# Moving norm statistics, a residual sum and half of a routing norm between engines and steps of a decoder layer

**Trace summary.** The page is one execution under the profiler, slowest core; times in us unless marked ns, Lnnn a source line. Parts: engine busy times, 40 slices in busy tenths (PEclk is TensorE's granted clock), DMA queues, the critical chain, the costliest instruction groups (busy, mean ns, idle before and its releaser), DMA issues. The chain is left out here.

```text
span 1582.4 us, 31581 instructions
## 1 busy us (share of the span) xinstructions
PE 1427.2 (90%) x10070; PEld 1004.8 (63%) x10071; DVE 978.9 (62%) x2241; ACT 798.8 (50%) x1641; POOL 683.3 (43%) x724
## 2 busy tenths in 40 slices
PE   3799999999968989978999999999962999999997
PEld 2455655556537878865555555555432888888886
DVE  3677677776716768747877777777622444444443
ACT  1266565655634556533665665666531444444443
POOL 4345454444213435344556666656431233333333
PEclk9799999999989999988999999999975999999999
DMA  7533332333123666544334444444576233333331
GB/s 130 162 95 95 102 103 82 93 97 102 58 62 110 218 202 214 197 159 129 94 103 135 127 137 131 142 125 130 185 286 222 49 52 51 54 52 53 54 52 30
DMA packets 182150, 184.87 MB, mean 117 GB/s; under 512 B 49425, under 2 KB 160401, under 8 KB 181009
## 3 DMA queue, kind: packets, MB, share of 16 engines
q1 hardware_dynamic: 158752, 148.43, 31.3%
q0 software_dynamic: 13296, 17.09, 6.3%
q10 hardware_dynamic: 9984, 17.85, 3.4%
HBM read 109.92 MB, written 74.26 MB: 116 GB/s over the span
## 5 line engine op out<-in xcount | busy, mean ns | idle before, releaser
L1017 DVE TENSOR_REDUCE self_maxes<-self_row 128x1 f32<-128x384 f32 (+3 forms) x352 | 214.2, 638 | 95.4 <-PE self_row L519 94.4
L1017 DVE TENSOR_REDUCE ffn_maxes<-ffn_row 128x1 f32<-128x384 f32 (+3 forms) x352 | 216.2, 636 | 84.9 <-PE ffn_row L519 83.6
L696 ACT ACTIVATE ffn_probs<-ffn_key 128x512 f32<-128x512 f32 (+1 forms) x352 | 186.3, 558 | 95.0 <-PE ffn_key L531 91.7
L696 ACT ACTIVATE self_probs<-self_key 128x512 f32<-128x512 f32 (+1 forms) x352 | 185.6, 558 | 96.0 <-PE self_key L531 92.4
L1783 POOL DMA_INDIRECT out_dram<-expert_result,expert_meta x71 | 110.5, 1557 | 259.1 <-issue 109.1
L1138 POOL TENSOR_SCALAR_AFFINE_SELECT self_probs<-self_probs 128x512 f32<-128x512 f32 x128 | 80.5, 635 | 162.4 <-ACT self_probs L696 162.3
L516 PE MATMUL self_row<-k_rows,self_q_rows 96*128 96x384 bf16 (+3 forms) x512 | 131.3, 309 | 15.3 <-DMA k_rows<-self_parts 11.6
L516 PE MATMUL ffn_row<-k_rows,ffn_q_rows 96*128 96x384 bf16 (+3 forms) x512 | 132.4, 312 | 12.1 <-DVE ffn_maxes L1017 8.6
L1841 ACT ACTIVATE expert_hidden_t_hi<-expert_ht 128x512 fp32r<-128x512 f32 x71 | 42.5, 598 | 187.0 <-PE expert_ht L1804 187.0
L531 PE MATMUL ffn_key<-ffn_q_rows,k_rows 98*128 98x256 bf16 (+3 forms) x512 | 128.7, 305 | 5.1 <-DMA ffn_q_rows<-ffn_max 3.6
L531 PE MATMUL self_key<-self_q_rows,k_rows 98*128 98x256 bf16 (+3 forms) x512 | 127.1, 301 | 3.1 <-DMA self_q_rows<-self_max 1.7
(11 more groups left out here) (334 smaller groups left out, 3721.9 us busy)
## 6 DMA issues: line engine op xcount, KB each, us to landing
split_weights<-y_sb SPq DMA_DIRECT2D x64, 256.0 KB, 2.6
hidden_w<-split_weights ACTq DMA_DIRECT2D x8, 2048.0 KB, 14.6
self_q_rows<-self_parts SPq DMA_DIRECT2D x192, 64.0 KB, 2.3
k_rows<-self_parts SPq DMA_DIRECT2D x192, 64.0 KB, 2.3
y_sb<-in_L_ffn_w_dram SPq DMA_DIRECT2D x48, 256.0 KB, 3.3
ffn_q_rows<-ffn_parts SPq DMA_DIRECT2D x192, 64.0 KB, 2.3
k_rows<-ffn_parts SPq DMA_DIRECT2D x192, 64.0 KB, 2.3
y_sb<-sorted_rows SPq DMA_DIRECT2D x71, 128.0 KB, 2.1
```

Of the source, the lines that this page charges most:

```text
L696: act.activation(probs[g % 2][:, at:at + len(heads) * n], key_ps[(u + g) % 2][:, 0:len(heads) * n], ACT.Exp, scale=DK ** -0.5).then_inc(ex ...
L1017: dve.tensor_reduce(maxes[g % 2][:, heads[0]:heads[-1] + 1, qt], row_ps[step % ROW_BANKS][:, 0:len(heads) * n].rearrange("p (h n) -> p h n ...
```

**Timings so far.**

| what | before |
|---|---|
| median of 3 runs | 1582.01 us (1578.89 to 1583.6) |
| the profiled execution | 1584.18 us, span 1582.4 us |
| granted TensorE clock, mean | 0.955 |
| busy: PE, DVE, ACT, POOL | 1427.2, 978.9, 798.8, 683.3 us |
| 60 to 440 us (first attention): PE, DVE, ACT, POOL busy | 374.50, 272.68, 231.72, 168.87 us |
| first attention, PE waited for `self_maxes`, `self_rest` | 2.5, 1.1 us |
| 880 to 940 us (second attention): PE, DVE, ACT, POOL busy | 57.29, 45.64, 35.36, 39.84 us |

**Task.**

```python
x = x + attn(layernorm(x), ...)             # causal, 16 heads of 16, bias bo
x = x + xattn(layernorm(x), ctx, ctx, ...)  # one head, 256 wide
x = x + ffn(layernorm(x), ...)
# where ffn(x) is
h = ln1_scale * norm(x) + ln1_shift
x = x + attention(h, wq, wk, wv, wo, bo)    # the second causal attention, 16 heads
h = ln2_scale * norm(x) + ln2_shift
return x + moe_ff(h, gate_w, w1, w2, w3)    # top 2 of 8 experts, softmax over the two
```

**Modification.** In both attentions the statistics of the norm move: the first half joins step (2, 1), where `q0` is projected, and the second half with its end joins step (2, 5), where `k0` and `q1` are projected. In the second attention the routing job `picked` moves one step earlier; the sum `x_sb += y_sb` moves from VectorE to GpSimd; and the routing norm of rows 2 and 3 (`nm1`) moves from ScalarE at step (0, 8) to VectorE at step (0, 9). The transposes of these rows, `rt0`, stay at (0, 10).

```diff
-    (2, 1): [("mx1", 0, None), ("q0", 1, 0)],
-    (2, 3): [("mt1", 0, 1), ("stats1", 2, None)],
-    (2, 5): [("k0", 1, 1), ("q1", 1, 0)],
-    (2, 6): [("stats2", 2, None)],
-    (2, 7): [("stats3", 2, None)],
+    (2, 1): [("mx1", 0, None), ("stats1", 2, None), ("q0", 1, 0)],
+    (2, 3): [("mt1", 0, 1)],
+    (2, 5): [("stats2", 2, None), ("stats3", 2, None), ("k0", 1, 1), ("q1", 1, 0)],
...
-    (0, 8): [("nm1", -2, None)],
+    (0, 9): [("nm1", -2, None)],
...
-    (2, 5): [("base", -2, None)],
-    (2, 6): [("picked", -2, None)],
+    (2, 5): [("base", -2, None), ("picked", -2, None)],
...
-                                if job in ("nm0", "nm1"):
+                                if job == "nm0":
                                     act.wait_ge(root_done, (b + 1) * 2)
-                                    for t in (0, 1) if job == "nm0" else (2, 3):
+                                    for t in (0, 1):
...
+                    elif job == "nm1":
+                        dve.wait_ge(root_done, (b + 1) * 2)
+                        for t in (2, 3):
+                            ins = dve.tensor_scalar(tok[:, t, 0:D], tok[:, t, 0:D], rroot[:, t:t + 1], rneg[:, t:t + 1], ALU.mult, ALU.add)
+                        ins.then_inc(rows_normed, 1)
...
                                         dve.tensor_tensor(ys, src, ys, ALU.add).then_inc(misc_free[bank], 1)
-                                        dve.wait_ge(misc_free[bank], turn + 1)
-                                        dve.tensor_tensor(xs, ys, xs, ALU.add).then_inc(stream_done, 1)
...
+                                elif job in ("wo0", "wo1") and not first:
+                                    wait_apart(pool, misc_free[bank], turn + 1, passed["pool"])
+                                    xs, ys = (rows[:, bass.ds(b * TT + 2 * int(job[2]), 2), 0:D] for rows in (x_sb, y_sb))
+                                    pool.tensor_tensor(xs, ys, xs, ALU.add).then_inc(stream_done, 1)
```

**Predicted.** TensorE was taken to pace the second attention. A net 0.9 us a sequence gave 7 us over eight; the first attention's perhaps 1 us might be lost at the end: 1582 - 7 = 1575 us, range 1566 to 1584.

**Outcome.** New time over old: 1.0029, so close to no change.

The kernel became slower: 1583.55 us (median of 20 runs, 1579.06 to 1589.94) against 1578.95 us before (20 runs, 1574.58 to 1585.64). The ratio is 1.0029, 95% interval 1.0016 to 1.0041. The profiled execution of after happened to be a short one: its span is 1579.8 us against 1582.4 us for the profiled one of before. So the two traces are read stage by stage and not by their ends; from the last root of the first attention's norm to the bias load of the second attention, mostly the cross attention, which the change doesn't touch, after took 335 us and before 341 us.

What follows compares the result with a forecast made beforehand.

Steps and rivals of the forecast that it cites:

- The bound: Second attention: TensorE works almost without a gap, so the change wins only what it idles, at most 18 us over eight.
- The moved statistics and sums: Both attentions: 60% of TensorE's two VectorE waits won in the second, 1.1 us a sequence; first perhaps 1 us.
- The half routing norm on VectorE: Second attention, before the transposes: wait for the rows, 0.4 us a sequence, hardly shrinks; worth nothing or 0.2 us lost.
- The end: Sequence 7's routing, nothing beside it: sums queued on GpSimd before the root may lose the first attention's perhaps 1 us.
- The strongest way to the other side: Routing rows' transposes: half norm held for most of a 1.89 us operation, TensorE waits 1.5 us more; kernel 1586 us.
- the band of 0.3%: Whole kernel: chance 0.30 for a time within 0.3%, against 0.58 for faster and 0.12 for slower.

**Why the prediction was wrong.**

**The bound.** I took TensorE to set the pace of the second attention and the change to be worth only what TensorE idles. That held in the steady sequences of the second attention: what they gained or lost is TensorE's waits, and the clock behind them.

**The moved statistics and sums.** I reckoned 60% of TensorE's waits for VectorE's row maxima as won, 1.1 us a sequence or 9 us over eight, and perhaps 1 us in the first attention. The mechanism was right and the size near: with the routing norm left on ScalarE at its old step and all else changed, the kernel took 1567.62 us against 1578.93, 11.3 us less. TensorE's waits for these maxima over 340 us fell from 11.0 to 4.9 us, 1.0 us a sequence over six, close to my term. The first attention gave 3.0 us instead of 1.

**The half routing norm on VectorE.** Here the prediction failed. The norm of two of the four row blocks of a sequence (`nm1`) moved from ScalarE to VectorE, one step nearer to TensorE's transposes of them. The prediction saw the mechanism, from a cast of 16 columns that took 1.43 us beside a GpSimd operation of 1.89 us, and saw that the new place lies one step behind the start of such an operation. It then priced this at nothing, or at 0.2 us lost a sequence, on the ground that TensorE's wait for the rows "hardly shrinks", and gave the bad case as the less likely side. That wait was 0.5 us a sequence; it became 2.5 us, in each of the five sequences in which GpSimd norms a next one. So the term was not 0 to 0.2 us a sequence but 2.0 us in five of them, with a fall of the clock on top. The main cause of the measured outcome is this: **two instructions of 256 columns on VectorE, 0.73 us together when GpSimd leaves them alone, are held by GpSimd's subtraction of 1.89 us and the mask behind it and take 2.77 us, and TensorE waits 2.5 us for them in five of the eight sequences.** In the other three, where GpSimd has no next sequence to norm, the same two instructions of the changed kernel took 0.73 to 0.74 us. Moving this job alone into the kernel before cost 14.8 us (1593.72 against 1578.93). Keeping the job on ScalarE but at the later step gave 1569.34 us, so it is not the lateness. Moving GpSimd's norm of the next sequence up to two steps away from it, with nothing else of the change altered, brought the whole change from 1583.55 to 1571.93 us.

The prediction treated the hold as a matter of chance; it was none. GpSimd's operations on the next sequence's norm follow its first mask of the group in program order, and VectorE reaches `nm1` behind the reduction of the same step; both hang on the same step of TensorE. In all five sequences with a next norm the two instructions took 2.77 us to the hundredth. What meets once in a periodic schedule meets in each period that has both jobs, so the price of a meeting was the full overlap times five and not a chance of it; nor was it times eight, since the last three sequences lack one of the two jobs.

The Trainium skill, "SBUF — State Buffer", section "Who interferes with whom", says that `copy`, `cast` and `tensor_scalar` on VectorE can take a port pair that is shared with GpSimd, for the whole instruction, and that the loser blocks fully instead of sharing. The trace agrees: 2.77 us beside GpSimd, 0.73 us without it, while reductions of PSUM rows kept their 0.68 us beside the same GpSimd work. The page also says that whoever issues first gets the pair. The order of the records does not bear that out: VectorE's starts at 866.07 us and GpSimd's subtraction at 866.17 us, and VectorE lost, as in the four other sequences with starts 0.08 to 0.10 us apart. It came while the GpSimd operation ahead (865.18 to 866.19) was still running, and the next one followed that without a gap.

**The clock.** I had no term for it. After the 2.5 us in which TensorE waited, the granted clock fell to 0.50 (1.2 GHz) in three of the five sequences, which took 60.0 to 60.4 us against 57.1 to 57.2 us for the two others: another 3 us each. Against the kernel with the routing norm on ScalarE at its old step the five sequences of the trace took 294.8 instead of 277.4 us. Of the 17.4 us, 5 x (2.5 - 0.5) = 10 us are the wait itself, and the other 7 us are the net of such falls. That these falls are due to the wait was not isolated by a run. What speaks for it: granted clock means of 0.97 and 0.98 over 760 to 1100 us in the two kernels with the 2.5 us wait (the change, and the kernel before with this job alone moved), and 0.99 to 1.00 in the four others; and in the kernel with GpSimd's norm moved a wait of 3.2 us, the only long one of that stretch, was followed by 0.50 over 768 to 770 us. What speaks against it as the whole account: one kernel without such a wait lost 1.6 us to a fall in one sequence, and in one of the three sequences here part of the slow clock came 10 us later, while TensorE was busy.

**The end.** I feared that sums queued on GpSimd would delay the routing of the last sequence. Nothing of the kind: the stretch behind the last steady sequence became 7.0 us shorter, sums and all. By one profiled execution of each kernel it took 124.1 us before and 121.0 and 120.8 us with the rest of the change and the norm on ScalarE, against 116.9 us with the half norm on VectorE as the only change, 117.1 us with the whole change and 117.7 us with GpSimd's norm moved. So here, where GpSimd has no next norm beside it, the half on VectorE seems to be a gain. About 1 us of it is seen: in the last sequence ScalarE's four row blocks took 2.07 us, its two 1.09 us. Where the rest comes from is open.

**The strongest way to the other side.** I had written it down as the half norm being held for most of a 1.89 us operation, 1.5 us more wait, 1586 us. That is the mechanism that was found, but the number agrees in part by luck: the added wait was 2.0 us in five sequences and not 1.5 us in eight, the clock added about 7 us, and the gains beside it were larger than reckoned. It is also luck that the time lies inside the range of 1566 to 1584 us, which was counted from 1582 us, a median of three runs; over twenty runs the kernel before takes 1578.95 us, and counted from there 4.6 us of loss would be above the range. The direction was wrong. The chances hid that: a loss of 0.29% still falls within the band of 0.3% that had 0.30, as 1586 us against 1582 us would have. But the sum of the forecast was a gain of 7 us, and a mechanism whose two parts were both seen in the profile belonged in that sum.

**What to carry to other kernels.**

Before a cast, copy or `tensor_scalar` from SBUF moves to VectorE, look at what GpSimd runs in the same step: if an operation of 1.9 us stands there, price the instruction at that operation's end, in every period in which the two meet, and not at its own 0.4 us; count these periods (here five of eight). When two moves are made together, price them apart: here a gain of 11 us and a loss of 15 to 16 us came out as a loss of 0.3%. And a wait of the pacing engine may cost more than its length: here the lower clock was granted after it in three of five cases.

**What the runs showed of the hardware.**

The hold does not depend on how much VectorE has to do: after the change a VectorE `TENSOR_SCALAR` on 4 columns (the variance of the routing norm, start 920.86 us) took 0.61 instead of 0.16 us while a GpSimd mask ran beside it (920.78 to 921.44 us). The delay goes the other way as well: with GpSimd's norm moved, the first of its two masks began during VectorE's two instructions, and the two masks took 1.42 us against 1.21 us in the kernel before, whose masks had no such neighbour.

The granted clock could drop for parts of a sequence in which TensorE had been busy without a wait for 8 us: 0.72 over 932 to 938 us in the kernel with the routing norm on ScalarE, at a cost of 1.6 us in that sequence (56.8 against 55.2 us). No run here shows what set it off.

The sum on GpSimd took 1.08 to 1.29 us against 0.69 to 1.08 us on VectorE. That it is slower there cost nothing, since no wait of TensorE for it appears in the profile.
